# One written-out stage for the neural memory and the four-bit network, with groups in lockstep on half partitions

**Trace summary.** One profiled execution on the slowest core, in us unless ns is written; L12 is line 12 of the kernel. 1 busy time (PEld: TensorE's weight loads), 2 busy tenths in 40 slices (PEclk: granted clock), 3 DMA queues, 4 the chain that ended last, 5 costly groups with the idle time before them and its releaser, 6 DMA issues. The chain is left out here.

```text
span 6631.3 us, 159046 instructions
## 1 busy us (share of the span) xinstructions
PE 5114.5 (77%) x66175; PEld 3132.5 (47%) x66184; DVE 4426.9 (67%) x6690; ACT 2321.3 (35%) x3151; POOL 3243.7 (49%) x1930
## 2 busy tenths in 40 slices
PE   4999699889979997998899789967777585145634
PEld 2555355445544454554455445547755463014523
DVE  4455399779958995997799689941147452264488
ACT  1444355435534552554355345510023221011112
POOL 4720277557737772775477367713013477300056
PEclk8899899999989998999999999975578676555566
DMA  3000100000000000000000000014112124200000
GB/s 103 2 3 2 28 9 10 22 10 11 9 21 12 12 7 24 10 10 21 10 12 9 21 12 12 7 40 172 57 53 62 38 65 93 51 0 0 0 4 13
DMA packets 228088, 175.24 MB, mean 26 GB/s; under 512 B 130841, under 2 KB 199464, under 8 KB 225768
## 3 DMA queue, kind: packets, MB, share of 16 engines
q1 hardware_dynamic: 201288, 127.75, 6.7%
q0 software_dynamic: 25856, 34.30, 2.1%
q10 hardware_dynamic: 288, 3.34, 0.1%
HBM read 102.94 MB, written 50.96 MB: 23 GB/s over the span
## 5 line engine op out<-in xcount | busy, mean ns | idle before, releaser
L1180 POOL TENSOR_TENSOR Lrn<-Lss,Lmhalf 128x16 f32<-128x16 f32 x384 | 1119.3, 2915 | 531.2 <-DVE Lss L1096 531.2
L936 PE MATMUL LpsT<-Luw,LxsT 128*32 128x512 f32 x6144 | 822.2, 606 | 58.4 <-issue 34.5
L1186 POOL TENSOR_TENSOR Lra<-Lra,Lrn 128x1024 f32<-128x1024 f32 x384 | 730.5, 1902 | 45.4 <-POOL Lrn L1180 30.4
L1027 ACT ACTIVATE LU<-LpsT 128x512 f32<-128x512 f32 x768 | 456.9, 595 | 539.1 <-PE LpsT L936 539.0
L1092 DVE TENSOR_REDUCE Lss<-Lsq 128x16 f32<-128x1024 f32 x384 | 466.6, 1215 | 152.9 <-ACT Lsq L1023 150.6
L1198 POOL TENSOR_TENSOR Lpr<-Lpr,Lrden 128x1024 f32<-128x1024 f32 x192 | 365.2, 1902 | 285.2 <-DVE Lrden L1158 285.2
L1114 DVE TENSOR_TENSOR Lra<-Lra,Lrb 128x1024 f32<-128x1024 f32 x384 | 468.9, 1221 | 6.5
L924 PE MATMUL LpsK<-Lwqk,LxsT 128*128 128x512 f32 x768 | 396.8, 641 | 45.7 <-ACT LkT L1044 32.3
L957 PE MATMUL LpsU<-LkT,LqT 64*32 64x64 f32 x24576 | 425.6, 219 | 0.0
L924 PE MATMUL LpsQ<-Lwqk,LxsT 128*128 128x512 f32 x768 | 390.2, 631 | 36.9 <-ACT LqT L1032 15.6
L957 PEld LDWEIGHTS LpsU<-LkT,LqT 64*32 64x32 f32 x24576 | 384.1, 109 | 63.2 <-issue 46.6
(11 more groups left out here) (588 smaller groups left out, 10649.0 us busy)
## 6 DMA issues: line engine op xcount, KB each, us to landing
Rtoep<-Kernels SPq DMA_DIRECT2D x8, 4096.0 KB, 13.5
Lwqk<-L_ffn_Wqkv SPq DMA_DIRECT2D x7, 1024.0 KB, 5.0
Lxs<-XF SPq DMA_DIRECT2D x50, 128.0 KB
Lxs<-XF SPq DMA_DIRECT2D x50, 127.0 KB
LxsA<-LXA SPq DMA_DIRECT2D x48, 128.0 KB
LxsA<-LXA SPq DMA_DIRECT2D x48, 127.0 KB
BySlot<-L_ffn_c_empty SPq DMA_DIRECT2D x1, 5152.0 KB, 33.0
Cxb<-BySlot SPq DMA_DIRECT2D x16, 322.0 KB, 3.2
```

The costliest lines, as they stand in the source:

```text
L936: m = nc.tensor.matmul(psT[32 * q:32 * q + 32, :], xsT[:, par, j, 32 * n:32 * n + 32], uw[:, q, :, :], start=True, stop=True, tile_positio ...
L1027: nc.scalar.activation(U[:, j, n, :], psT[:], ACT.Copy).then_inc(S["u_copied"], 1)
L1180: nc.gpsimd.tensor_tensor(rn[:, 16 * s:16 * s + 16], ss[:, 16 * s:16 * s + 16], mhalf[:, 16 * s:16 * s + 16], ALU.pow).then_inc(S["rn_read ...
L1186: nc.gpsimd.tensor_tensor(A, A, bcast(rn[:, 16 * s:16 * s + 16], 2, LD), ALU.mult).then_inc(S[nrm], 1)
```

**Starting point.**

| | before |
|---|---|
| median of 3 runs | 6629.44 us (6621.75 to 6632.57) |
| the profiled execution's own time | 6633.18 us |
| its span in the profile | 6631.3 us |
| PE busy | 5114.5 us (77%) |
| PE weight loads | 3132.5 us (47%) |
| DVE busy | 4426.9 us (67%) |
| ACT busy | 2321.3 us (35%) |
| POOL busy | 3243.7 us (49%) |

**Computes.**

```python
xn = _layernorm(x)
x = x + memory(xn) + fp4_network(xn)

# neural memory, D = 32, chunks of 64 tokens
k, v, q = (causal_dwconv(hidden @ W.T, cw, cb) for ...)
alpha = (sigmoid(hidden @ aW.T + ab) * 0.1).mean(-1)
eta   = (sigmoid(hidden @ eW.T + eb) * 0.9 + 0.05).mean(-1)
theta = (softplus(hidden @ tW.T + tb) * 0.1).mean(-1)
for c0 in range(0, S, 64):
    g = grad(mem_loss)(W_state, k[chunk], v[chunk]) * 0.1      # per token
    g = g * minimum(1 / norm(g), 1)
    # per token: S = eta S - theta g;  W = (1 - alpha) W + S
    h = silu(einsum('btd,btod->bto', q[chunk], W1t))           # W after each token
    outs.append(einsum('bto,btpo->btp', h, W2t))
out = retrieved @ Wo.T
out = out * rsqrt(mean(out * out) + EPS) * norm_g
return out * (hidden @ gW.T + gb)

# four-bit network: every operand rounded in blocks of 16 to 8 magnitudes and a sign
h = silu(fp4_linear(x, w_gate)) * fp4_linear(x, w_up)
return fp4_linear(h, w_down)
```

**Change tried.** One function, `memory_and_fp4`, takes the place of both. All its loops are written out.

- Loading: weights come stacked and tiled from the host, 17 transfers in place of 79 and 3.
- Preparation: tensors by token hold group 0 on partitions 0 to 63 and group 1 on 64 to 127, so one instruction serves both. The rounding of the network's weights stands between its steps.
- Chain: one instruction serves both groups at most steps. The state is also kept compact (32 columns a matrix, `Wc`, `Sc`) and copied into one of two block-diagonal matrices; the update is 40 small products on tiles of TensorE, without a mask. Reads of chunk k-1 stand within chunk k.
- Network: its rounding units of batch k stand between the steps of chunk k, and reads share PSUM (`psG` for gate and up, `psT` for all turns).
- Output: two buffers deep, x transposed anew, `norm_g` folded into the gate's weights.

```diff
-def fp4_ffn(nc, X, XF, c, w):
...
-def neural_memory(nc, X, XF, c, w):
...
-                    with pe.Fori(0, NC) as k:
...
-                            for a in range(2):
-                                o = lambda s: psW[:, a, s * P:(s + 1) * P]
-                                nc.tensor.matmul(o(0), stt[:, g, a, :], src[:, g, 1, :], start=True, stop=True)
-                                nc.tensor.matmul(o(1), hw[:, g, a, :], src[:, g, 0, :], start=True, stop=True)
-                                m = nc.tensor.matmul(o(2), src[:, g, 0, :], hw[:, g, a, :], start=True, stop=True)
-                            m.then_inc(R["upd"], 1)
...
+def memory_and_fp4(nc, X, XF, c, wm, wf):
...
+                    weights(0)
+                    conv(0)
+                    weights(1)
+                    conv(1)
+                    decay(0)
+                    decay(1)
+                    token_decay(0)
+                    softplus(0)
+                    softplus(1)
+                    token_decay(1)
+                    weights(2)
+                    token_decay(2)
+                    token_decay(3)
...
+                    def update(k):
+                        pe.wait_ge(R["hw"], k + 1)
+                        pe.wait_ge(R["tok"], k + 1)
+                        pe.wait_ge(R["squared"], k + 1)
+                        for g in range(G):
+                            s = grp[g]
+                            for r in range(4):
+                                q = quad[r]
+                                o = psA[q, g, 0:192].rearrange("p (i a c) -> p i a c", i=3, a=2)
+                                for a, kx in enumerate((kw, ks)):
+                                    nc.tensor.matmul(o[:, 0, a, :], kx[s, k, q], src[s, k % 2, 1, q], start=True, stop=True, tile_position=(64 * g, 32 * r))
+                                    nc.tensor.matmul(o[:, 1, a, :], hw[s, a, q], src[s, k % 2, 0, q], start=True, stop=True, tile_position=(64 * g, 32 * r))
+                                m = nc.tensor.matmul(o[:, 2], src[s, k % 2, 0, q], hw[s, :, q], start=True, stop=True, tile_position=(64 * g, 32 * r))
+                        m.then_inc(R["upd"], 1)
...
+                    inner_state(0)
+                    turn_x(0)
+                    gate_matrix(0, 0)
+                    for k in range(NC):
+                        if k > 0:
+                            read_inner(k - 1)
+                        predict(k)
+                        up_matrix(k, 0)
+                        if k > 0:
+                            turn_h(k - 1, 1)
+                        back(k)
+                        gate_matrix(k, 1)
+                        by_token(k)
+                        up_matrix(k, 1)
+                        if k > 0:
+                            down(k - 1, 1)
+                            read_products(k - 1)
+                        if k + 1 < NC:
+                            turn_x(k + 1)
+                        if k > 0:
+                            read_outer(k - 1)
+                        update(k)
+                        turn_h(k, 0)
+                        if k + 1 < NC:
+                            gate_matrix(k + 1, 0)
+                            inner_state(k + 1)
+                        down(k, 0)
...
+                    X0, X1 = units[0], units[1]
+                    front(X0)
+                    front(X1)
+                    count(X0)
+                    finish(X0)
+                    for k in range(NC):
+                        h0, h1 = ("h", k, 0), ("h", k, 1)
+                        x1 = ("x", k + 1, 0) if k + 1 < NC else None
+                        hidden(k)
+                        if x1:
+                            count(x1)
+                        error(k)
+                        if not x1:
+                            if k > 0:
+                                read_hidden(k - 1)
+                        front(h0)
+                        slope(k)
+                        if x1:
+                            finish(x1)
+                            if k > 0:
+                                read_hidden(k - 1)
+                        norms(k)
+                        count(h0)
+                        if k > 0:
+                            read_weights(k - 1)
+                        clip(k)
+                        front(h1)
+                        finish(h0)
+                        move(k)
+                        if k > 0:
+                            add(k - 1)
+                        count(h1)
+                        if k + 2 < NC:
+                            front(("x", k + 2, 0))
+                        finish(h1)
+                    read_hidden(NC - 1)
+                    read_weights(NC - 1)
+                    add(NC - 1)
...
-        neural_memory(nc, X, XF, c, w["L3_attn"])
-        fp4_ffn(nc, X, XF, c, w["L3_ffn"])
+        memory_and_fp4(nc, X, XF, c, w["L3_attn"], w["L3_ffn"])
```

More of the change, by code:

```diff
@@ L2385, in fp4 @@
     step(nc.vector.tensor_tensor(out, lo, bcast(am, 2, QB), ALU.mult))
-def fp4_ffn(nc, X, XF, c, w):
+MD, CH, NC, G = 32, 64, 8, 2
+def memory_and_fp4(nc, X, XF, c, wm, wf):
     with ExitStack() as ctx:
[L2390 to L2394, removed]
-        gT = sb("gT", [P, QI]); uT = sb("uT", [P, QI]); dT = sb("dT", [P, 3, D])
[L2396 to L2401, removed]
-        ident = c["ident"]
[L2403 to L2447, removed]
@@ new lines, in memory_and_fp4 @@
+        RET = Q
+        mw = sb("mw", [P, 4, 512]); mse = sb("mse", [P, NC, 4]); th = sb("th", [P, NC, 4]); k2 = sb("k2", [P, NC, 4])
+        kqm = sb("kqm", [P, 4, 512]); kw = sb("kw", [P, NC, P]); ks = sb("ks", [P, NC, P])
+        W3 = sb("W3", [P, 2, G, 3, P]); S3 = sb("S3", [P, 2, G, 2, P]); Wc = sb("Wc", [P, G, 3, MD]); Sc = sb("Sc", [P, G, 3, MD])
+        gT = sb("gT", [P, QI]); uT = sb("uT", [P, QI]); dT = sb("dT", [P, 3, D])
+        ident = c["ident"]
+        S = {n: sem(n) for n in """raw_loaded loaded cleared set x_turned xT_ready projected conv relu gates_read sigmoids abs_ready exp_ready log_ready splus
+          a_mean e_mean om_ready et_ready scanned decayed picked m64_read theta th_ready kq_ready kqm_ready k_turned squared kw_ready chain w_chain
+          w_xn w_sign w_quantised w_turned w_copied scaled filled""".split()}
@@ new lines, in turn_weights @@
+                            m = nc.tensor.transpose(ps[0:nf, 2, a * P:(a + 1) * P], flat[:, f0:f0 + nf], ident[:])
+                        m.then_inc(S["w_turned"], 1)
+                    for n in range(4):
+                        turn_x(n)
+                    project(0)
+                    for n in range(4, 8):
+                        turn_x(n)
+                    project(1)
+                    means(0)
+                    means(1)
+                    picks(0)
+                    products()
@@ new lines, in _ @@
+                @block.gpsimd
+                def _(g_):
+                    nc.gpsimd.memset(W3[:], 0.0)
+                    nc.gpsimd.memset(S3[:], 0.0)
+                    nc.gpsimd.memset(Sc[:], 0.0)
+                    nc.gpsimd.memset(half[:], 0.5)
+                    nc.gpsimd.memset(mhalf[:], -0.5)
+                    nc.gpsimd.memset(ones1[:], 1.0).then_inc(S["set"], 1)
+                    g_.wait_ge(S["set"], 1)
+                    g_.wait_ge(S["loaded"], 14 * 16)
+                    for r in range(4):
+                        q = quad[r]
+                        nc.gpsimd.tensor_copy(W3[q, 0, :, :, q], Wc[q]).then_inc(S["filled"], 1)
+                        g_.wait_ge(S["filled"], r + 1)
+                    nc.gpsimd.tensor_tensor(gwT[:], gwT[:], ng[:], ALU.mult)
+                    nc.gpsimd.tensor_tensor(gb[:], gb[:], ng[0:1, :], ALU.mult).then_inc(S["scaled"], 1)
+                    for g in range(G):
+                        g_.wait_ge(S["scanned"], g + 1)
+                        nc.gpsimd.tensor_tensor(QW[:, g, :], Q[:, g, :], A[:, 0, g, :], ALU.mult)
+                        nc.gpsimd.tensor_tensor(QS[:, g, :], Q[:, g, :], A[:, 1, g, :], ALU.mult).then_inc(S["decayed"], 1)
@@ new lines, in memory_and_fp4 @@
+        with ExitStack() as inner:
+            isb = lambda n, s: inner.enter_context(nc.sbuf_tensor("Mc_" + n, s, F32))
+            ips = lambda n, s: inner.enter_context(nc.psum_tensor("Mc_" + n, s, F32))
+            tmp = {k: isb(k, [P, 2, 44, QB]) for k in ("xn", "ab", "hi", "sg", "ms")}
+            tmp.update({k: isb(k, [P, 1, 44, QB]) for k in ("one", "lo")})
+            tmp.update({k: isb(k, [P, 2, 44]) for k in ("am", "rc")})
+            xq = isb("xq", [P, 2, 32, QB]); xqT = isb("xqT", [P, 2, 512])
+            sl = isb("sl", [P, 2, QI]); h = isb("h", [P, 2, 44, QB]); hq = isb("hq", [P, 2, 44, QB]); hqT = isb("hqT", [P, 2, 2, 3, P])
+            sig = isb("sig", [P, P]); om1 = isb("om1", [P, P]); hT = isb("hT", [P, 2, P]); eT = isb("eT", [P, P]); dz = isb("dz", [P, P])
```

(195 more changed lines are left out.)

1012 lines of the change are left out of this document (462 added, 550 removed).

**Outcome.** Run time went down by 5.2%.

| | before | after |
|---|---|---|
| median | 6629.91 us (6621.75 to 6632.57, 4 runs) | 6282.57 us (6281.96 to 6283.53, 4 runs) |
| ratio, 95% interval | | 0.9478 (0.9462 to 0.9495) |
| span of the profiled execution | 6631.3 us | 6280.6 us |

The account below looks back on a forecast made before the run. VectorE was to bound the merged loop: preparation and weights to 5852, 352 us for eight chunks plus 25 to 6229, output 52 and store 11 to 6292, plus 2 gives 6294 us; 8 in 10 between 6245 and 6345.

Parts of the forecast that it names:

- The kernel before runs stages one behind another, set by VectorE's order and waits: Kernel before, where the change acts: stages run in sequence, each set by DVE order and waits; chain 285 us, network 287.
- Preparation and weights, 110 us: Preparation and weight rounding: with most loading and doubled half-partition work removed, they together end about 110 us after 5742, at 5852.
- A merged chunk of 44 us: 40 us of VectorE, 4 of waits, above all around the forty small update products: Merged loop: 40 us of DVE work plus 4 us of in-order waits make 44 us a chunk, 352 for eight.
- The loads per chunk, 18.4 and 30.7 us on VectorE, 18.3 and 13.9 on TensorE: Before, per chunk: chain (two groups) and rounding take 18.4 and 30.7 us on DVE; TensorE needs 18.3 and 13.9, 32 together.
- the 9 assumed: Chain in its new form: DVE work falls from 18.4 to about 9 us a chunk, one instruction serving both groups.
- VectorE alone as the bound of the merged loop: Merged loop: DVE's 40 us a chunk exceeds TensorE's 32, so DVE bounds the loop.
- 25 us for filling and draining: Merged loop: 25 us for filling and draining on top of 352 us for eight chunks, ending at 6229.
- The output part, 52 us: Output part: 52 of about 65 us remain, two buffers deep but with the transposes of x added.
- The way to end slower: Chain and rounding units wait for each other on four engines; a chunk over 86 us ends above 6630; chance slower 0.02.

**Why the prediction was right, and where its terms were off.**

The kernel before took 6629.9 us and the changed one 6282.6 us; 6294 us were forecast, in a range of 6245 to 6345. The measured gain has three main causes. Loading, preparation and the rounding of the weights fell from 245 to 99 us, by 145. The chain of the memory fell from 284 to 160 us when it was run alone in its new form (the changed kernel with the network's batches behind the chain, 6369.9 us), by 125; which part of the new form gives how much, no run separates. And the interleaving of chain and network in one loop (the merged loop) took a further 87 us, from 439 to 351. The network's new form gave 8 us, and the output part gave 6 back.

- **The kernel before runs stages one behind another, set by VectorE's order and waits.** Right in the main, and wrong for the output part, where TensorE was busy 57.5 of 63.7 us. In the chain VectorE was busy 135 of 285 us, and each chunk went through round trips, as these waits of the kernel before show:

```profile
6148.87 0.23 DVE L2991 TENSOR_TENSOR Mh<-MpsR,Msq 128x64 f32<-128x64 f32 x1 [3.28 <-ACT Msq L2934]
...
6156.43 0.96 DVE L3003 TENSOR_TENSOR Mupd<-MpsW,Mbd 128x768 f32<-128x768 f32 x1 [4.43 <-PE MpsW L2913]
```

- **Preparation and weights, 110 us.** Measured 99 us from the last norm. The loading gap of 36.9 us on VectorE became 4.9 us. The work by token is done once for both groups: VectorE's busy time of preparation and weights fell from 134 to 87 us. So 47 of the 145 us are work that VectorE no longer does, and 98 are its waits. With the rounding of the weights moved behind the rest the kernel took 18 us more by medians and 10 us by ratios, so its place between the steps helps, by an amount that stays open. How the other waits divide between the fewer transfers and the new order, no run tells.
- **A merged chunk of 44 us: 40 us of VectorE, 4 of waits, above all around the forty small update products.** Measured 42.3 us, of which VectorE is busy 39.3 to 40.2. The 4 us were put in the wrong place: the forty products run side by side and end 4 us before they are needed, and with the set issued twice the kernel took 6282.8 us, no more. The Trainium skill, "TensorE: Matmul & The Clock Gate", section "Part 3: Packing small matmuls", says that products at distinct tile positions of the array overlap in time. The trace agrees: the forty took 2.4 us here, 60 ns apiece, though each record of one lasts about 200 ns.
- **The loads per chunk, 18.4 and 30.7 us on VectorE, 18.3 and 13.9 on TensorE.** The windows that these were read from reach into the stages beside them. By the windows of chain and network alone they were 16.9 and 31.0 us on VectorE and 19.2 and 16.4 on TensorE, 36 together for TensorE and not 32. VectorE's sum moves by less than 1 us, and TensorE stays below it, so nothing hung on this. In the new form the chain, run alone, needed 7.1 us of VectorE a chunk and not the 9 assumed, and the network 31.7.
- **VectorE alone as the bound of the merged loop.** Half right. With one comparison fewer in each rounding unit, 4.1 us a chunk by its rows, the loop fell by only 13 us and not 33. With three of GpSimd's operations in each rounding unit left out and VectorE's stream unchanged it fell by 39 us, and the kernel took 6244.6 us. The loop is bound by VectorE together with GpSimd: three comparisons of 704 elements took 5.16 us beside GpSimd's work and 2.74 without it. The sum came out near, because the rows of before that it used already held this price. In the network before, the same three comparisons took from 3.19 to 4.54 us:

```profile
6592.39 3.19 DVE L2598 SCALAR_TENSOR_TENSOR Flo<-Fab,Flo 128x704 f32<-128x704 f32 x3
...
6606.50 4.54 DVE L2598 SCALAR_TENSOR_TENSOR Flo<-Fab,Flo 128x704 f32<-128x704 f32 x3
```

- **25 us for filling and draining.** Measured 13 us, as 351 less eight chunks of 42.3.
- **The output part, 52 us.** This step failed. It took two buffers for a gain, as if waits set the part. TensorE set it: it was busy 57.5 of 63.7 us before, and is busy 67.2 of 71 us after, at the 1.2 GHz level in both. What the change adds, the transposes of x, takes 1.1 us a batch, and a batch went from 7.07 to 7.99 us, so the part took 70 us. With the 32 one-row bias products left out it took 42 us, and the kernel 6253.9 us.
- **The way to end slower.** A merged chunk above 86 us did not come near. It is only 3.5 us longer than the work of chain and network on VectorE, 7.1 and 31.7 us when each runs alone.

That the total came out 11 us from the forecast is in part luck, because errors cancelled: 11 us too long in the preparation, 26 in the merged loop (14 in its chunks and 12 in filling and draining), 18 too short in the output part, and 9 us that unchanged code ahead of the last norm took longer in this profile.

**What to carry to other kernels.**

A latency chain and a throughput stream in one loop cost here what the busiest engine needs for both, 7 and 32 us a step, and 3.5 us more. Before counting on the overlap, ask what a new form of the chain would gain by itself: here that was worth more, 125 us against 87. Look at the window of each stage before a second buffer: in the output part one engine was busy nine tenths of the time, and the second buffer brought nothing that the rows show. There the one-row products for a bias were the costly part, 28 us in all; what folding them into something else would cost, no run here tells. And a slow instance of an instruction is not what its removal returns: look at what the engine beside it does at that moment.

**What the runs showed of the hardware.**

- VectorE and GpSimd hold each other up. A tensor_scalar of 128x4 took 1.19 us beside GpSimd's 128x704 operations and 0.16 us without them, while a reciprocal of 128x4 took 0.18 us in both. The two slow tensor_scalars ended at 5964.45 and 5965.78, and the GpSimd operations beside them at 5964.42 and 5965.75. Leaving out 19.5 of GpSimd's 25.1 us a chunk shortened the chunk from 42.3 to 37.5 us. On GpSimd a product of 128x704 took 1.37 us in one place of a chunk and 2.03 us in another, beside VectorE's three comparisons. By the Trainium skill, "SBUF — State Buffer", section "Who interferes with whom", a VectorE instruction with two SBUF inputs contends with a GpSimd instruction that reads SBUF, a tensor_scalar can do so in a two-port mode, and the one that comes second waits for the whole other instruction. The traces agree: the slow ones are comparisons with two SBUF inputs and tensor_scalar, and the two tensor_scalars end with GpSimd's operations to within 0.03 us.
- At one granted clock, 0.50, four full products by turns with four one-row products took 5.5 us, and the four full ones alone 1.9 us. So a one-row product cost 0.9 us in this alternation, and a full one alone 0.5 us. Why the alternation is that slow, no run here tells.
- TensorE stayed at 1.2 GHz through 71 us in which it was busy 95% of the time with those products. Once they were left out it rose to 2.4 GHz within the same part, about 17 us into it, after 10 us in which it was busy 98% of the time; it was back at 1.2 GHz about 10 us later, after batches with waits of 1.5 us, and then rose again. In the merged loop, with a busy share of 60%, the mean granted clock was 0.68 to 0.70; the chain alone, with a busy share of 66%, ran at 0.50.
